# Two graph layers over 100,000 nodes: new instruction orders and lags in both node passes, the gate product shared by GpSimd and VectorE, deeper rings, a smaller selection matrix

## The chip, the core and the metric

The kernel runs on one core of a Trainium2 chip. The core has TensorE (PE, with its weight load shown apart as PEld), VectorE (DVE), ScalarE (ACT), GpSimd (POOL) and SyncE (SP), and DMA queues that SP, POOL and ACT issue into. The metric is the device time of one execution in microseconds (us), and lower is better. Three executions of the kernel before gave a median of 2495.47 us, from 2494.39 to 2495.85.

## The reference

`x` holds N = 100000 nodes of 128 numbers; `src`, `dst` and `edge_type_8` name E = 25000 edges, sorted by `dst`. There are two layers, each behind a layernorm and a relu and each added to what came in:

```
h = relu(layernorm(x))                      # layer 0: attention, 4 heads x 32
x = x + GAT(h @ W, softmax over the edges into a node and its self loop) + bias
h = relu(layernorm(x))                      # layer 1: typed messages and a GRU
m = segment_sum((h[src] @ message_W[type] + message_b[type]), dst)
r, z = sigmoid(gi_r + gh_r), sigmoid(gi_z + gh_z)   # gi = m @ w_ih.T + b, gh = h @ w_hh.T + b
n = tanh(gi_n + r * gh_n)
x = x + (1 - z) * n + z * h
```

For a node without an edge, `m` is zero and the attention has only the self loop, so its result is its own row through `W`, and its GRU needs no message.

## The kernel before

The nodes are 196 chunks of 512 rows, the edges 49 chunks of 512, and 7 edge chunks make a batch. Four stages follow each other, with a barrier of all engines between them.

The **setup** loads weights, turns the edge lists into index columns and builds constants. One of these is `choose` [112, 28, 128], which POOL sets to zero (L370) and then selects (L386). Times a matrix of per-edge weights it spreads one edge tile's four head weights over 128 rows on TensorE.

The **first node pass** takes each chunk as if no edge led to it. SP loads it (L529), DVE takes its statistics (`stats_0`, L588), ACT the square root (`deviation`, L671, once for four chunks, a quad) and the normalisation (`norm_0`, L679). PE transposes it (`tr_0`, L707), ACT applies the relu (`relu_0`, L687), and PE adds bias and multiplies by `W` (`w_mm`, L716 and L719). DVE adds the input row (`add_x1`, L652) and takes the statistics of the sum (`stats_1`, L596), ACT keeps the values (`keep_values`, L694), and SP stores a record of 544 KB per chunk (L538) to `half_rows`. Beside that POOL fills a table `home`: ten initial pieces (`set_home`, L542, SP's DMA of what POOL counts at L555), then 196 indirect scatters (L562), 196 indirect gathers (L568) and a copy (L572).

The **second node pass** does the GRU of every node: load (L829), norms (ACT L1096), transposes (PE L1146), relu (ACT L1105), gates R, N and Z (PE L1153, L1156, L1159), sigmoids (ACT L1112, L1119), `reset_gate` (DVE L890), tanh (ACT L1123), `h_minus_n` (DVE L896), `z_times` (POOL L870), `mix` (DVE L900), a transpose back (PE L1166), `add_out` (DVE L907) and a store (SP L837). Interleaved with it is the attention of the edges: POOL gathers two rows per edge tile (L860, L863), DVE forms logits and works a softmax for each batch (the `chain` steps), weights the values (`scale` L1024, `accumulate` L1034), adds (`add_edges` L1041) and takes statistics, whose variance (`edge_variance`, DVE L1068) goes to POOL for the power -1/2 (`edge_root`, L877), then back to DVE (`edge_shift`, L1073 and L1074).

The **edge pass** multiplies messages by eight typed matrices (PE L1433), runs the GRU of the nodes with edges and scatters the rows to `out`.

The order on every engine is written by hand. Each engine calls `walk` with stages, and a stage's body `n` is emitted at its beat, stages of the same beat in the order in which they are listed:

```
for beat in range(beats):
    for i, (at, count, body) in enumerate(stages):
        while nxt[i] < count and at(nxt[i]) <= beat:
            body(nxt[i])
            nxt[i] += 1
```

`lag(k)` puts chunk n at beat n+k, `per_quad(k)` quad q at 4q+k, and `value_beat`, `chain`, `logit_beat` and `gather_beat` map edge work to beats. Beats don't bind the engines to each other; semaphores do. Inside an engine the order is fixed, so an instruction that waits holds all behind it.

Of the kernel before, what the change touches and what calls it, by code (L numbers as in the profile page):

```python
# [28 lines left out]
LANES = HEADS * BT  # L29
WCOLS = F + 2 * HEADS  # L30
# [36 lines left out]
def build(nc, x, src, dst, etype, W, att_src, att_dst, bias, msg_W, msg_b, w_ih, w_hh, b_ih, b_hh, out):  # L67
# [26 lines left out]
    with ExitStack() as ctx:  # L94
# [43 lines left out]
        msgW_sb = sb("msgW_sb", [F, ETYPES, F])  # L138
# [4 lines left out]
        choose = sb("choose", [LANES, BT, F])  # L143
# [4 lines left out]
        with ExitStack() as ectx:  # L148
            def tmp(name, shape, dt=F32):
# [32 lines left out]
                     (msgW_sb[:, :, :], msg_W.rearrange("t k o -> k t o")),  # L182
# [83 lines left out]
            with ExitStack() as fctx:  # L266
# [82 lines left out]
            consts, headmask, attblk, wt_ps, wt_sb, log_ps, parts, typed, keep_landed, reached, reach_ps = map(  # L349
                new_sem, "consts headmask attblk wt_ps wt_sb log_ps parts typed keep_landed reached reach_ps".split())  # L350
            with nc.Block() as block:
                @block.sync
                def _(sp):
# [8 lines left out]
                    for h in range(HEADS):  # L362
                        sp.dma_start(KEEP[h * BT:(h + 1) * BT, :, :], e_keep.rearrange("(b t p) -> t b p", b=BATCHES, p=ROWS)).then_inc(keep_landed, 16)

                @block.gpsimd
                def _(pool):
# [19 lines left out]
                    pool.affine_select(out=v, in_=v, compare_op=ALU.not_equal, fill=1.0, base=0,  # L386
                                       pattern=[[-1, BT], [-BT, HEADS], [0, C]], channel_multiplier=1)
# [91 lines left out]
        with ExitStack() as nctx:  # L479
# [41 lines left out]
            with nc.Block() as block:  # L521
                @block.sync
                def _(sp):
# [21 lines left out]
                    walk(NODE_CHUNKS + 30, (lag(6), 10, set_home), (lag(0), NODE_CHUNKS, load), (lag(26), NODE_CHUNKS, store))  # L545
# [29 lines left out]
                def _(dve):  # L575
# [79 lines left out]
                    def keep_norm(q):  # L655
# [3 lines left out]
                    walk(NODE_CHUNKS + 40, (lag(18), NODE_CHUNKS, add_x1), (per_quad(11), QUADS + LATE, sum_halves),  # L659
                         (per_quad(13), QUADS + LATE, first_root), (lag(19), NODE_CHUNKS, stats_1), (per_quad(11), QUADS + LATE, square),  # L660
                         (per_quad(13), QUADS + LATE, half_root), (lag(6), NODE_CHUNKS, stats_0), (per_quad(11), QUADS + LATE, variance),
                         (per_quad(13), QUADS + LATE, correction),
                         (per_quad(14), QUADS + LATE, root), (per_quad(15), QUADS + LATE, shift), (per_quad(16 + 4 * LATE), QUADS, keep_norm))

                @block.scalar
                def _(act):
# [22 lines left out]
                    def keep_values(c):  # L689
                        q = c // QUAD  # L690
                        act.wait_ge(x1, c + 1)
                        if q >= 4 and c % QUAD == 0:
# [4 lines left out]
                    walk(NODE_CHUNKS + 40, (lag(19), NODE_CHUNKS, keep_values), (per_quad(12), QUADS + LATE, deviation),  # L697
                         (lag(16), NODE_CHUNKS, norm_0), (lag(17), NODE_CHUNKS, relu_0))

                @block.tensor  # L700
                def _(pe):
# [21 lines left out]
                    walk(NODE_CHUNKS + 40, (lag(17), NODE_CHUNKS, w_mm), (lag(16), NODE_CHUNKS, tr_0))  # L723
# [6 lines left out]
        XDEEP = 13  # L730
# [5 lines left out]
        with ExitStack() as gctx:  # L736
# [3 lines left out]
            def sem(name):  # L740
# [13 lines left out]
            norm, tr, relu, gate_r, gate_z, gate_n, r_ready, z_ready, nt, nn, diff, zdiff, summed, trd, outsum = map(  # L754
                sem, "norm tr relu gate_r gate_z gate_n r_ready z_ready nt nn diff zdiff summed trd outsum".split())
# [3 lines left out]
            LOG = ring("gLOG", 2, [ROWS, 2, HEADS, BT])  # L759
# [30 lines left out]
            RS = ring("gRS", 2, small)  # L790
# [29 lines left out]
            with nc.Block() as block:  # L820
                @block.sync
                def _(sp):
# [21 lines left out]
                    walk(BEATS, (lag(0), NODE_CHUNKS, load), (lag(13), NODE_CHUNKS, store), (value_beat(5), EDGE_CHUNKS, store_edges))  # L844
# [6 lines left out]
                def _(pool):  # L851
# [15 lines left out]
                    def z_times(c):  # L867
                        pool.wait_ge(diff, c + 1)
                        pool.wait_ge(z_ready, c + 1)
                        pool.tensor_tensor(D[c % 3][:, :], Z[c % 2][:, :], D[c % 3][:, :], ALU.mult).then_inc(zdiff, 1)  # L870

                    def edge_root(g):
                        b = g % 2
                        pool.wait_ge(eve, g + 1)
                        if g >= 2:
                            pool.wait_ge(enb, g - 1)
                        pool.tensor_tensor(RS[b][:, :], VE[b][:, :], minus_half[:, :], ALU.pow).then_inc(erstd, 1)  # L877

                    pool.memset(MC[0][:, :, 0:1], 0.0)
                    pool.memset(SC[0][:, :, 0:1], 0.0).then_inc(cleared, 1)  # L880
                    walk(BEATS, (lag(8), NODE_CHUNKS, z_times), (value_beat(3), EDGE_CHUNKS, edge_root), (gather_beat, EDGE_TILES, gather))

                @block.vector
                def _(dve):
                    def reset_gate(c):
                        dve.wait_ge(gate_n, c + 1)
                        dve.wait_ge(r_ready, c + 1)
                        if c >= 3:
                            dve.wait_ge(summed, c - 2)
                        dve.scalar_tensor_tensor(NN[c % 3][:, :], P_N[:, :], bhh[:, 2:3], R[c % 2][:, :], ALU.add, ALU.mult).then_inc(nt, 1)  # L890

# [340 lines left out]
        with ExitStack() as mctx:  # L1232
# [31 lines left out]
            with nc.Block() as block:  # L1264
# [153 lines left out]
                def _(pe):  # L1418
# [66 lines left out]
```

## Time and profile before

| what | us |
|---|---|
| median of three executions | 2495.47 |
| the profiled execution: its own time | 2485.55 |
| the profiled execution: its span in the trace | 2483.8 |
| setup | 0 to 53.8 |
| first node pass | 53.8 to 732.0 |
| second node pass | 732.0 to 1755.9 |
| edge pass | 1755.9 to 2483.8 |

The stages are read from the first instruction of each: SP's first load of the first pass stands at 53.8, its first load of the second at 731.98. The profiled execution is 9.9 us shorter than the median; its span and its own time differ by 1.75 us. Busy times and shares of an engine are those of a window, and the granted clock (PEclk) is 1.00 at 2.4 GHz and 0.50 at 1.2 GHz.

### The profile page before, as it was taken

To read this page: it belongs to the slowest core of one execution; us is meant where nothing else is said; L and a number is where in the kernel's file an instruction comes from. 1 tells how busy PE (TensorE), PEld (TensorE's weight loads), DVE (VectorE), ACT (ScalarE), POOL (GpSimd) and SP (SyncE) were. 2 spreads that over 40 slices of the span, in tenths; PEclk is the share of its full clock that TensorE was granted. 3 is DMA by queue.
4 is the path that set the end of the run, shared out by engine and by line. 5 is a ranking of instruction groups with operands and counts; after the bars stand their busy time and mean duration, and the time that the engine had idled before them with its cause. 6 is when DMAs were issued, how large, how long until landed. Compare 5 with 4: busy or idle time off the path is not lost. (4 is left out here: it accounts for less than half of the span.)

```text
span 2483.8 us, 35326 instructions
## 1 busy us (share of the span) xinstructions
PE 2080.8 (84%) x8381; PEld 1228.0 (49%) x8381; DVE 1878.3 (76%) x5050; ACT 1629.0 (66%) x3505; POOL 1766.2 (71%) x1454
## 2 busy tenths in 40 slices
PE   1678788888847798888888888899599999999995
PEld 0566566666633355454545445555244444444442
DVE  5578877777745688888888888898477777777773
ACT  0588887878857887878787878888344444444441
POOL 2677777776018888888888887633668888888885
PEclk9987886766779998989999989999799999999997
DMA  2677877777665565556565555543523333333320
GB/s 71 190 270 266 268 268 247 260 254 252 242 253 150 155 165 161 160 153 171 155 175 157 166 163 148 163 130 108 153 80 84 92 90 92 92 96 92 89 59 30
DMA packets 302032, 395.59 MB, mean 159 GB/s; under 512 B 38210, under 2 KB 197798, under 8 KB 301826
## 3 DMA queue, kind: packets, MB, share of 16 engines
q1 hardware_dynamic: 257926, 324.38, 40.9%
q0 software_dynamic: 40768, 67.94, 11.4%
q8 instruction: 71, 1.16, 0.2%
q10 hardware_dynamic: 3132, 1.00, 0.2%
q14 instruction: 135, 1.11, 0.1%
HBM read 200.50 MB, written 195.46 MB: 159 GB/s over the span
## 5 line engine op out<-in xcount | busy, mean ns | idle before, releaser
L719 PE MATMUL nP_W<-W_all,nHT 128*128 128x136 f32 x1568 | 316.6, 361 | 106.5 <-ACT nHT L687 95.0
L870 POOL TENSOR_TENSOR gD<-gZ,gD 128x512 f32<-128x512 f32 x196 | 261.8, 1336 | 139.2 <-DVE gD L896 135.7
L719 PEld LDWEIGHTS nP_W<-W_all,nHT 128*128 128x128 f32 x1568 | 266.7, 249 | 184.5 <-ACT nHT L687 183.9
L1311 POOL DMA_INDIRECT out<-mOUT,end_idx x196 | 286.8, 1463 | 84.3 <-issue 57.0
L1433 PE MATMUL mP<-mHM,msgW_sb 128*128 128x512 f32 x784 | 346.2, 594 | 0.0
L1301 POOL DMA_INDIRECT mXS<-half_rows,src_home x196 | 286.6, 1462 | 70.0 <-issue 58.5
L1096 ACT ACTIVATE gHN<-gXR 128x128 f32<-128x128 f32 x784 | 321.1, 484 | 18.7 <-DMA gXR<-half_rows 18.7
L679 ACT ACTIVATE nHN<-nX,nRN 128x128 f32<-128x128 f32 x784 | 321.4, 486 | 0.0
L860 POOL DMA_INDIRECT gVS<-half_rows,src_half x196 | 244.2, 1246 | 38.0 <-issue 37.1
L863 POOL DMA_INDIRECT gDR<-half_rows,dst_idx x196 | 217.7, 1110 | 59.7 <-issue 58.8
L1332 DVE SCALAR_TENSOR_TENSOR mHM<-mTYPE,mHS 128x512 f32<-128x512 int32 x392 | 239.5, 674 | 9.5 <-ACT mHS L1396 9.5
L568 POOL DMA_INDIRECT nHOMES<-home,src_idx x196 | 195.9, 1000 | 66.5 <-issue 63.2
L1156 PE MATMUL gP<-gHT,whh_T 128*128 128x512 f32 x392 | 219.4, 643 | 26.0 <-DVE gNN L890 25.3
L562 POOL DMA_INDIRECT home<-nVALUE,end_idx x196 | 191.2, 975 | 69.9 <-issue 69.9
L652 DVE TENSOR_TENSOR nREC<-nP_W,nX 128x512 f32<-128x512 f32 x196 | 135.0, 689 | 139.8 <-PE nP_W L719 139.0
L1123 ACT ACTIVATE gNN<-gNN,bih 128x512 f32<-128x512 f32 x196 | 141.2, 720 | 136.0 <-DVE gNN L890 135.4
L1433 PEld LDWEIGHTS mP<-mHM,msgW_sb 128*128 128x128 f32 x784 | 146.0, 191 | 166.1 <-issue 159.1
L1153 PE MATMUL gP<-gHT,whh_T 128*128 128x512 f32 x392 | 214.6, 631 | 0.0
L900 DVE TENSOR_TENSOR gD<-gD,gNN 128x512 f32<-128x512 f32 x196 | 134.0, 684 | 104.9 <-POOL gD L870 104.7
L1159 PE MATMUL gP<-gHT,whh_T 128*128 128x512 f32 x392 | 209.6, 617 | 0.0
L1396 ACT ACTIVATE mHS<-mP 128x512 f32<-128x512 f32 x49 | 29.3, 597 | 262.9 <-PE mP L1425 262.9
L588 DVE BATCH_NORM_STATS2 nST<-nX 128x6 f32<-128x128 f32 x784 | 168.4, 277 | 19.0 <-DMA nX<-in_x 19.0
(226 smaller groups left out, 4365.3 us busy)
## 6 DMA issues: line engine op xcount, KB each, us to landing
half_rows<-nREC SPq DMA_DIRECT2D x196, 544.0 KB
gXR<-half_rows SPq DMA_DIRECT2D x196, 260.0 KB, 4.5
nX<-in_x SPq DMA_DIRECT2D x196, 256.0 KB, 2.9
out<-gOUT SPq DMA_DIRECT2D x196, 256.0 KB, 4.0
half_rows<-gXE SPq DMA_DIRECT2D x49, 272.0 KB
mXD<-half_rows SPq DMA_DIRECT2D x49, 260.0 KB, 4.1
mTYPE<-e_type SPq DMA_DIRECT2D x49, 256.0 KB, 3.1
mKP<-e_keep SPq DMA_DIRECT2D x49, 256.0 KB, 3.5
```

Source lines behind the costliest of these rows:

```text
L679: i = act.activation(HN[c % 2][:, j, :], X[c % 16][:, j, :], ACT.Identity, bias=RN[q % 2][:, 0, c % QUAD, j, 1:2], scale=RN[q % 2][:, 0, c ...
L719: i = pe.matmul(P[:, j // 2, j % 2 * WCOLS:(j % 2 + 1) * WCOLS], HT[c % 2][:, j * ROWS:(j + 1) * ROWS], W_all[:, :], start=False, stop=(j ...
L860: pool.indirect_dma_start(out=VS[b][:, j, :], out_offset=None, in_=node_halves, in_offset=bass.IndirectOffsetOnAxis(ap=src_half[:, t:t + 1 ...
L863: pool.indirect_dma_start(out=DR[b][:, j, :], out_offset=None, in_=table, in_offset=bass.IndirectOffsetOnAxis(ap=dst_idx[:, t:t + 1], axis=0),
L870: pool.tensor_tensor(D[c % 3][:, :], Z[c % 2][:, :], D[c % 3][:, :], ALU.mult).then_inc(zdiff, 1)
L1096: i = act.activation(HN[c % 2][:, j, :], XR[c % XDEEP][:, j, 0:F], ACT.Identity, bias=XR[c % XDEEP][:, j, F + 1:F + 2], scale=XR[c % XDEEP ...
L1153: pe.matmul(P_R[:, :], whh_T[:, 0, :], HT[c % 4][:, :], start=True, stop=True).then_inc(gate_r, 1)
L1156: pe.matmul(P_N[:, :], whh_T[:, 2, :], HT[c % 4][:, :], start=True, stop=True).then_inc(gate_n, 1)
L1301: pool.indirect_dma_start(out=XS[b][:, j, :], out_offset=None, in_=half_rows, in_offset=bass.IndirectOffsetOnAxis(ap=src_home[:, t:t + 1], ...
L1311: pool.indirect_dma_start(out=out, out_offset=bass.IndirectOffsetOnAxis(ap=end_idx[:, t:t + 1], axis=0), in_=OUT[b][:, j, :], in_offset=No ...
L1332: dve.scalar_tensor_tensor(HM[ETYPES * b + t][:, :], TYPE[k][:, :], float(t), HS[c % 3][:, :], ALU.is_equal, ALU.mult).then_inc(masked, 1)
L1433: pe.matmul(P_M[:, :], msgW_sb[:, t, :], HM[ETYPES * (c % 2) + t][:, :], start=(t == 0), stop=False).then_inc(msg_used, 1)
```

## The change

It rewrites the stages of both node passes. Some stages take other lags, and nearly all lists have another order. In the first pass:

```
# SP
-walk(NODE_CHUNKS + 30, (lag(6), 10, set_home), (lag(0), NODE_CHUNKS, load), (lag(26), NODE_CHUNKS, store))
+walk(NODE_CHUNKS + 30, (lag(26), NODE_CHUNKS, store), (lag(0), NODE_CHUNKS, load), (lag(10), 10, set_home))
# DVE
...
-     (per_quad(13), QUADS + LATE, half_root), (lag(6), NODE_CHUNKS, stats_0), (per_quad(11), QUADS + LATE, variance),
...
+walk(NODE_CHUNKS + 40, (per_quad(30), QUADS, keep_norm), (lag(9), NODE_CHUNKS, stats_0), (per_quad(14), QUADS + LATE, first_root), (lag(19), NODE_CHUNKS, add_x1),
...
# ACT
-walk(NODE_CHUNKS + 40, (lag(19), NODE_CHUNKS, keep_values), (per_quad(12), QUADS + LATE, deviation),
-     (lag(16), NODE_CHUNKS, norm_0), (lag(17), NODE_CHUNKS, relu_0))
+walk(NODE_CHUNKS + 40, (lag(20), NODE_CHUNKS, keep_values), (lag(17), NODE_CHUNKS, relu_0), (per_quad(13), QUADS + LATE, deviation), (lag(15), NODE_CHUNKS, norm_0))
# PE
-walk(NODE_CHUNKS + 40, (lag(17), NODE_CHUNKS, w_mm), (lag(16), NODE_CHUNKS, tr_0))
+walk(NODE_CHUNKS + 40, (lag(16), NODE_CHUNKS, tr_0), (lag(17), NODE_CHUNKS, w_mm))
```

In the second pass `z_times` of the even chunks stays on POOL and that of the odd ones goes to DVE; rings are deeper (XR 13 to 15, NN and D 3 to 4); the relu waits for `gate_z` in place of `gate_n`; POOL's `edge_root` writes straight into XE, so that DVE's copy at L1073 and the tile RS go:

```
-walk(BEATS, (lag(8), NODE_CHUNKS, z_times), (value_beat(3), EDGE_CHUNKS, edge_root), (gather_beat, EDGE_TILES, gather))
+walk(BEATS, (late(6, ON_POOL), len(ON_POOL), z_times), (gather_beat, EDGE_TILES, gather), (value_beat(2), EDGE_CHUNKS, edge_root))
...
+    def z_times(k):
+        c = ON_DVE[k]
+        dve.wait_ge(diff, c + 1)
+        dve.wait_ge(z_ready, c + 1)
+        dve.tensor_tensor(D[c % D_DEEP][:, :], Z[c % Z_DEEP][:, :], D[c % D_DEEP][:, :], ALU.mult).then_inc(zdiff_dve, 1)
...
-walk(BEATS, (lag(11), NODE_CHUNKS, add_out), (lag(9), NODE_CHUNKS, mix),
...
-     (value_beat(0), EDGE_CHUNKS, scale), (value_beat(3), EDGE_CHUNKS, edge_variance),
...
+walk(BEATS, (late(9, ON_DVE), len(ON_DVE), z_times), (value_beat(4), EDGE_CHUNKS, edge_sums), (lag(12), NODE_CHUNKS, add_out),
+     (value_beat(5), EDGE_CHUNKS, edge_variance), (chain(5), BATCHES, keep_omega), (lag(10), NODE_CHUNKS, mix), (lag(8), NODE_CHUNKS, h_minus_n),
...
-     act.wait_ge(zdiff, c - 1)
+     if c - Z_DEEP in ON_POOL:
+         act.wait_ge(zdiff_pool, up_to(ON_POOL, c - Z_DEEP))
+     elif c >= Z_DEEP:
+         act.wait_ge(zdiff_dve, up_to(ON_DVE, c - Z_DEEP))
```

ACT's list of the second pass puts `norms` first and `tanhs` second; PE's puts `transposes` first and `tr_out` (lag 10 to 11) last; SP's puts the stores of edges first, then `store` (lag 13 to 11), then `load`.

`choose` shrinks to [112, 8, 128] (`GROUP` is 8, `GROUP_LANES` 32) by ordering the 112 lanes as (tile, head), so that a spread uses 32 rows (16 in the last group) of it instead of 112. The tables of the softmax follow that order:

```
-choose = sb("choose", [LANES, BT, F])
+choose = sb("choose", [LANES, GROUP, F])
...
-    i = pe.matmul(P_B[:, j * ROWS:(j + 1) * ROWS], choose[:, g % BATCH * TILES + j, :], RHO[b % 2][:, :], start=True, stop=True)
+    t = g % BATCH * TILES + j
+    k = slice(t // GROUP * GROUP_LANES, min(LANES, (t // GROUP + 1) * GROUP_LANES))
+    i = pe.matmul(P_B[:, j * ROWS:(j + 1) * ROWS], choose[k, t % GROUP, :], RHO[b % 2][k, :], start=True, stop=True)
```

POOL's one select of 3584 columns becomes four of 1024. The 512 KB of message weights are no longer loaded in the setup, but by ACT's queue at the start of the edge pass, and PE's first message waits for them.

Three places show the new orders. On PE, at the start of the first pass (nP_T and nP_W are PSUM, nHN the normalised chunk, nHT its relu), before:

```order
L707 MATMUL nP_T0<-ident,nHN0 128x128 x4
L716 MATMUL nP_W0<-bias_parts,ones_bf 128x272 x2
L719 MATMUL nP_W0<-W_all,nHT0 128x136 x4
L707 MATMUL nP_T1<-ident,nHN1 128x128 x4
L716 MATMUL nP_W1<-bias_parts,ones_bf 128x272 x2
L719 MATMUL nP_W1<-W_all,nHT1 128x136 x4
```

and with the change:

```order
L708 MATMUL nP_T0<-ident,nHN0 128x128 x4
L708 MATMUL nP_T1<-ident,nHN1 128x128 x4
L717 MATMUL nP_W0<-bias_parts,ones_bf 128x272 x2
L720 MATMUL nP_W0<-W_all,nHT0 128x136 x4
L708 MATMUL nP_T0<-ident,nHN0 128x128 x4
L717 MATMUL nP_W1<-bias_parts,ones_bf 128x272 x2
L720 MATMUL nP_W1<-W_all,nHT1 128x136 x4
```

A chunk's transposes now stand ahead of the product of the chunk before it. On POOL, in the second pass (gVS and gDR are the gathered rows, gD and gZ the operands of the gate product), before:

```order
L870 TENSOR_TENSOR gD0<-gZ1,gD0 128x512
L877 TENSOR_TENSOR gRS1<-gVE1,minus_half 128x4
L860 DMA gVS3<-half_rows,src_half 128x136
L863 DMA gDR3<-half_rows,dst_idx 128x272
L870 TENSOR_TENSOR gD1<-gZ0,gD1 128x512
L860 DMA gVS3<-half_rows,src_half 128x136
L863 DMA gDR3<-half_rows,dst_idx 128x272
```

and with the change:

```order
L885 TENSOR_TENSOR gD2<-gZ0,gD2 128x512
L874 DMA gVS3<-half_rows,src_half 128x136
L877 DMA gDR3<-half_rows,dst_idx 128x272
L890 TENSOR_TENSOR gXE1<-gVE1,minus_half 128x4
L874 DMA gVS3<-half_rows,src_half 128x136
L877 DMA gDR3<-half_rows,dst_idx 128x272
L885 TENSOR_TENSOR gD0<-gZ0,gD0 128x512
```

One gate product stands there for two to three pairs of gathers, where it was one for one or two.

## Rows read from the trace of the kernel before

**Rows 1.** The page, part 1: busy us of each engine, share of the span, instructions.

```profile
PE 2080.8 (84%) x8381; PEld 1228.0 (49%) x8381; DVE 1878.3 (76%) x5050; ACT 1629.0 (66%) x3505; POOL 1766.2 (71%) x1454
```

**Rows 2.** Windows: length, busy of PE, PEld, DVE, ACT, POOL; clock; DMA share; GB/s.

```profile
53.80:732.00 678.20, 528.79 (x2744) 402.17 (x2744) 504.46 (x2339) 518.52 (x1229) 409.78 (x405) 0.78 0.75 252
410.00:425.00 15.00, 14.50 (x58) 11.12 (x58) 10.32 (x50) 10.80 (x26) 11.52 (x12) 0.50 0.69 226
430.00:450.00 20.00, 14.73 (x108) 11.26 (x107) 17.95 (x85) 17.81 (x45) 15.20 (x16) 1.00 0.88 292
```

**Rows 3.** Timeline, first pass, low clock: start, us, engine, line, [idle before <-releaser].

```profile
407.00 2.18 PE L719 MATMUL nP_W<-W_all,nHT 128*128 128x136 f32 x8
...
408.97 1.06 PE L707 MATMUL nP_T<-ident,nHN 128*128 128x128 f32 x4
...
410.07 0.60 ACT L687 ACTIVATE nHT<-nP_T 128x512 f32<-128x512 f32 x1 [1.08 <-PE nP_T L707]
...
410.72 2.18 PE L719 MATMUL nP_W<-W_all,nHT 128*128 128x136 f32 x8
```

**Rows 4.** The same, a stretch at the full clock.

```profile
434.29 1.19 PE L719 MATMUL nP_W<-W_all,nHT 128*128 128x136 f32 x8 [0.56 <-ACT nHT L687]
...
436.82 1.19 PE L719 MATMUL nP_W<-W_all,nHT 128*128 128x136 f32 x8 [0.56 <-ACT nHT L687]
...
438.37 0.23 ACT L671 ACTIVATE nSD<-nVE 128x32 f32<-128x32 f32 x1 [1.09 <-DVE nVE L618]
...
440.67 1.19 PE L719 MATMUL nP_W<-W_all,nHT 128*128 128x136 f32 x8 [1.89 <-ACT nHT L687]
```

**Rows 5.** Timelines of POOL and SP: first scatter, copy, last stores of the first pass.

```profile
96.35 1.15 POOL L562 DMA_INDIRECT home<-nVALUE,end_idx  x1 [5.95 <-issue]
...
617.48 0.52 POOL L572 COPY src_home<-nHOMES 128x196 int32<-128x196 int32 x1 [3.58 <-DMA nHOMES<-home,src_idx]
...
711.59 16.87 SPq L538 DMA_DIRECT2D half_rows<-nREC  x12
```

**Rows 6.** Windows of the second pass, early, middle and late.

```profile
740.00:890.00 150.00, 121.05 (x438) 63.01 (x438) 91.89 (x184) 121.04 (x246) 127.05 (x107) 0.93 0.57 158
890.00:1600.00 710.00, 609.78 (x2579) 356.95 (x2579) 605.82 (x1387) 562.04 (x1137) 587.55 (x485) 0.94 0.58 163
1600.00:1737.00 137.00, 123.36 (x547) 71.52 (x545) 124.11 (x275) 116.76 (x240) 49.17 (x38) 0.99 0.43 119
```

**Rows 7.** The same windows, relu L1105 alone, one a chunk: ACT's busy us (count).

```profile
740.00:890.00 150.00, 17.76 (x31) 0.93 0.57 158
890.00:1600.00 710.00, 78.97 (x136) 0.94 0.58 163
1600.00:1737.00 137.00, 17.16 (x29) 0.99 0.43 119
```

**Rows 8.** Lines, 1000 to 1600: count, busy us, mean ns, idle before and releasers.

```profile
L860 POOL DMA_INDIRECT gVS<-half_rows,src_half x130 | 159.0, 1223 | 24.4 <-issue 23.6 <-ACT gZ L1119 0.5
L870 POOL TENSOR_TENSOR gD<-gZ,gD 128x512 f32<-128x512 f32 x116 | 154.3, 1331 | 41.5 <-DVE gD L896 38.9
L863 POOL DMA_INDIRECT gDR<-half_rows,dst_idx x130 | 148.8, 1144 | 39.6 <-issue 39.0 <-ACT gZ L1119 0.6
L896 DVE TENSOR_TENSOR gD<-gHT,gNN 128x512 f32<-128x512 f32 x115 | 78.3, 681 | 0.0
L1068 DVE SCALAR_TENSOR_TENSOR gVE<-gSS,gQQ 128x4 f32<-128x4 f32 x34 | 29.7, 874 | 0.5
L1073 DVE COPY gXE<-gRS 128x4 f32<-128x4 f32 x34 | 12.5, 369 | 0.0
```

**Rows 9.** The page, part 6: a DMA issue, and its median us to landing.

```profile
gDR<-half_rows,dst_idx POOLq DMA_INDIRECT x196, 4.0
```

**Rows 10.** Timelines of DVE in the setup and of PE in the edge pass.

```profile
31.65 4.10 DVE L395 CAST near_f<-near_i 98x512 f32<-98x512 int32 x1 [0.89 <-DMA near_i<-e_dst]
...
1777.46 2.76 PE L1433 MATMUL mP<-mHM,msgW_sb 128*128 128x512 f32 x3
```

More of the change, by code:

```diff
@@ L385, in _ @@
                     v = choose[:, :, :].rearrange("k t (h c) -> k t h c", h=HEADS)
-                    pool.affine_select(out=v, in_=v, compare_op=ALU.not_equal, fill=1.0, base=0,
-                                       pattern=[[-1, BT], [-BT, HEADS], [0, C]], channel_multiplier=1)
+                    for i in range(-(-LANES // GROUP_LANES)):
+                        if i:
+                            pool.wait_ge(chosen_set, i)
+                        pool.affine_select(out=v, in_=v, compare_op=ALU.not_equal, fill=1.0, base=-GROUP_LANES * i,
+                                           pattern=[[-HEADS, GROUP], [-1, HEADS], [0, C]], channel_multiplier=1).then_inc(chosen_set, 1)
                 @block.vector
@@ L729, in build, with up_to @@
         SPAN = 24
-        XDEEP = 13
+        XDEEP = 15
+        HT_DEEP, NN_DEEP, D_DEEP, R_DEEP, Z_DEEP = 4, 4, 4, 2, 2
+        ON_POOL = [c for c in range(NODE_CHUNKS) if c % 2 == 0]
+        ON_DVE = [c for c in range(NODE_CHUNKS) if c not in ON_POOL]
+        def up_to(chunks, c):
+            return sum(n <= c for n in chunks)
         def batch_beats(k, base):
@@ L798, in build, with late @@
                 sem, "scaled scaled_tr spread rb acc acc_tr xe ebn esums esquared eve erstd enb".split())
+            def late(k, chunks):
+                return lambda n: chunks[n] + k
             def gather_beat(t):
@@ L842, in store_edges @@
                         sp.dma_start(edge_rows(g), XE[g % 2][:, :, :]).then_inc(xe_stored[g % 2], 16)
-                    walk(BEATS, (lag(0), NODE_CHUNKS, load), (lag(13), NODE_CHUNKS, store), (value_beat(5), EDGE_CHUNKS, store_edges))
+                    walk(BEATS, (value_beat(6), EDGE_CHUNKS, store_edges), (lag(11), NODE_CHUNKS, store), (lag(0), NODE_CHUNKS, load))
                     for i, s in enumerate(out_stored):
@@ L943, in carry_max @@
                             dve.wait_ge(carry_mm, b)
-                        last = P_S[0:1, 256:256 + LANES].rearrange("p (h t) -> p h t", h=HEADS)
-                        cut = tile_cut[:, b, :].rearrange("p (h t) -> p h t", h=HEADS)
+                        last = P_S[0:1, 256:256 + LANES].rearrange("p (t h) -> p h t", h=HEADS)
+                        cut = tile_cut[:, b, :].rearrange("p (t h) -> p h t", h=HEADS)
                         m = MC[b % 2]
@@ L1182, in max_in @@
                         pe.wait_ge(max_row, b + 1)
-                        pe.matmul(P_S[0:LANES, 384:385], MROW[:, :, :].rearrange("p h t -> p (h t)"), one[:, :], start=True, stop=True).then_inc(carry_mm, 1)
+                        pe.matmul(P_S[0:LANES, 384:385], MROW[:, :, :].rearrange("p t h -> p (t h)"), one[:, :], start=True, stop=True).then_inc(carry_mm, 1)
                     def last_sum(b):
@@ L1192, in sum_in @@
                         pe.wait_ge(sum_row, b + 1)
-                        pe.matmul(P_S[0:LANES, 384:385], SROW[:, :, :].rearrange("p h t -> p (h t)"), one[:, :], start=True, stop=True).then_inc(sum_mm, 1)
+                        pe.matmul(P_S[0:LANES, 384:385], SROW[:, :, :].rearrange("p t h -> p (t h)"), one[:, :], start=True, stop=True).then_inc(sum_mm, 1)
                     def omega_cols(b):
```

154 lines of the change are left out of this document (76 added, 78 removed).

## The prediction

> **What bounds the kernel now.** I read the page first, then windows by stage, then timelines. The page says little: PE is busy for 84% of the span and no engine for more [rows 1], but the four stages have different limits.
>
> In the first node pass the windows show the clock alternating between two levels. At the low level (0.50, 1.2 GHz) PE is busy 14.50 of 15 us; at the full one (1.00, 2.4 GHz) it is busy 14.73 of 20, DVE 17.95 and ACT 17.81 [rows 2]. The timeline shows a loop through two engines in both. PE multiplies chunk c by W (2.18), transposes c+1 (1.06), ACT's relu waits for that (1.08) and takes 0.60, and only then can PE multiply again: one chunk in 410.72 - 407.00 = 3.72 us [rows 3]. At the full clock the loop takes 436.82 - 434.29 = 2.53 us three times; the fourth time ACT first waits 1.09 us for DVE's variance, PE then waits 1.89, and the chunk takes 440.67 - 436.82 = 3.85 [rows 4]. A quad is 3 x 2.53 + 3.85 = 11.44, so 2.86 a chunk. The pass's mean clock of 0.78 [rows 2] means 56% of its time at the full level (0.56 x 1.00 + 0.44 x 0.50), so a chunk takes 1 / (0.56 / 2.86 + 0.44 / 3.72) = 3.18 on average, 196 of them 623 us; the other 55 of the pass's 678 are filling and draining, 16.87 of them SP's last stores [rows 5].
>
> POOL's own chain in this pass is done earlier: it begins to scatter at 96.35 and its last copy ends at 617.48 + 0.52 = 618.0 [rows 5]. It hides behind the nodes by 114 us.
>
> In the second node pass the middle window has 136 chunks in 710 us, 5.22 each [rows 7]. There POOL is busy 587.55 / 136 = 4.32 a chunk [rows 6], and its indirect DMAs add (23.6 + 39.0) / 116 = 0.54 of issue time, so 4.86. What is left is mostly its wait for the difference from DVE: 38.9 / 116 = 0.34 [rows 8]. POOL is the bound. DVE has 605.82 / 136 = 4.45, PE 4.48, ACT 4.13 [rows 6]. Early, 31 chunks take 4.84 each, POOL again (127.05 / 31 = 4.10 and the issues). Late, without gathers, a chunk takes some 4.7, with DVE busy 124.11 of 137 [rows 6, 7].
>
> **The change, part by part.**
>
> *First pass.* PE now transposes c+1 ahead of the product of c, so ACT's relu of c+1 runs beside that product and the loop is cut. ACT's square root stands later and DVE's quad steps are spread, so the wait of 1.09 should go. What then bounds a full-clock chunk is ACT itself: the cycle of 2.53 in which it had no idle time, plus a quarter of the 0.23 square root, 2.59 [rows 4]. DVE's 17.95 us in 20 held seven chunks (20 / 2.86), 2.56 each [rows 2]. I take 2.65, 0.06 above ACT. The floor is 2.59, the ceiling the present 2.86. Does the clock hold? Nothing in the trace shows this order. For it: PE would be busy 14.73 / 7 = 2.10 of 2.65, 79% where it is 74% in the full-clock stretch now [rows 2], and in the second pass 81% goes with a clock of 0.93 [rows 6]. Against it: at the low level PE is busy 97% and the level stays. I take the full clock and price the rest as a rival. Then the nodes end at 51.3 (the start, below) + 55 + 196 x 2.65 = 625. DMA must move 800 KB in 2.65 us, 302 GB/s; it moved 292 at a share of 0.88 [rows 2], so there is room, little of it.
>
> POOL's chain comes out close to that. SP now issues eleven loads before its first piece of `home` instead of six; five loads of 256 KB at 292 GB/s are 4.4 us later. 618.0 + 4.4, less 2.5 for the setup, is 620. So the second pass begins at about 625 instead of 732: **-107**. Ends: -112, where POOL's chain takes over, and -38 (rival A).
>
> *Setup.* While POOL selects in `choose`, DVE's cast of 512 columns takes 4.10 us [rows 10], far more than the 0.68 that a floating-point instruction of 512 columns takes in [rows 8]; POOL's clearing and selecting hold it, I think. POOL now clears 1024 columns instead of 3584; four selects of 1024 are no less work than one of 3584. I take 2.5 off (it is in the 51.3 and the 620 above), between 0 and 4. The missing 512 KB load only takes traffic away.
>
> *Second pass.* Half the gate products leave POOL: 1.331 / 2 = 0.67, so 4.86 falls to 4.19. DVE gains half of a two-operand instruction, which by [rows 8] takes 0.681 on DVE: +0.34. It loses the copy, 12.5 / 116 = 0.11, and perhaps half of what L1068 is held (0.874 on average for an instruction with 4 columns): 0.10. So DVE is at 4.45 + 0.13 = 4.58, PE stays at 4.48, and the bound moves from POOL to DVE and PE together. No chain reaches its busiest engine's sum: the late window, DVE-bound now, has 4.72 (137 / 29) for 4.28, 10% more [rows 6, 7]. With 10% the middle chunk takes 5.0, with none 4.6; I take 4.8, between, since deeper rings and longer lags (the mix comes two beats after the difference, not one) should take some of the waits. 136 x (5.22 - 4.8) = 57. Early there is less edge work on DVE (91.89 / 31 = 2.96), so POOL's 0.67 counts: 4.84 to about 4.35, 31 x 0.49 = 15. Late: DVE gains 0.34 and loses 0.2 of 4.28 and stays near 4.7: 0. Together **-72**, from -35 (5.0 in the middle, 10 early, 5 lost late) to -104 (4.6 and 20 early).
>
> Two rows speak on whether DVE's new products stay at 0.681. L1068 averages 874 ns with 4 columns and L1073 369 with as many [rows 8], so some short instructions of DVE are held while POOL works. But L896, with two operands from SBUF too, averages 681 although POOL's products fill 154 of those 600 us [rows 8]. I take 0.681; were each new product to wait out one of POOL's, it would be rival B. The Trainium skill (SBUF — State Buffer, Who interferes with whom) speaks against the change here: a DVE instruction with two SBUF inputs contends with a GpSimd instruction that reads SBUF, and the one that comes second is blocked fully. L1068 agrees with that, L896 doesn't show it.
>
> *Message weights.* 512 KB at the edge pass's start; the first message is at 1777.46, 21 us after the pass begins [rows 10], and 512 KB at 292 GB/s is 2 us. Hidden; 0, at most +1.
>
> *Smaller spreads.* As many matmuls of as many columns, so 0.
>
> **Sum.** -107 - 72 = -179. The profiled execution's 2485.55 becomes 2307; it stands 9.9 us below the median, so against 2495.47 I say **2316**.
>
> **Rivals.**
> A. *The clock keeps its mix in the first pass.* PE at the low clock is then the bound with its own work, 14.50 / 15 x 3.72 = 3.60, so 1 / (0.56 / 2.65 + 0.44 / 3.60) = 3.00 a chunk: 51.3 + 55 + 588 = 694, a gain of 38 instead of 107: 2385. For it: the mean of 0.78 over the whole pass, and 97% busy at the low level without a rise [rows 2]. Against it: 0.93 and 0.94 in the second pass [rows 6]. If the clock stayed low throughout, 196 x 3.60 = 706, the pass would end at 812, 80 later than now, and the kernel come out near 2495 - 72 + 80 = 2503, no gain.
> B. *DVE is held by POOL.* Each of its 98 products waits out one of POOL's, 1.33 us [rows 8]: 98 x 1.33 = 130, more than the 72, so that the middle stays at about 5.2 a chunk, and what remains is the first pass and 10 of the early chunks: 2495 - 117 = 2378. For it L1068, against it L896. A new order in which DVE waits more would look the same. It is the Trainium skill's rule of the shared port (same section).
> C. *Slower.* POOL's `edge_root` now stands at value beat 2, and the variance that it reads at value beat 5. POOL waits there until it is three beats behind DVE, with gathers and gate products queued behind it. It decides from the point where that lag and a gather's landing, 4.0 us [rows 9], exceed the four beats between gather and logit: then the logits wait, and with them all of DVE. Three beats of 4.8 and 4.0 are 18.4 of 19.2 us, so it is close. If each of the 49 edge chunks paid one landing, 49 x 4.0 = 196: 2508. Against it: POOL, at 4.19 a beat, catches up 0.6 in each.
> D. *The second pass does better*, 4.6 a chunk in the middle: 2495 - 107 - 104 = 2284.
>
> **How the numbers follow.** Forecast 0.55, A 0.15 (and 0.03 for the low clock throughout), B 0.12, D 0.10, C 0.05. The range goes from D, less 14 for the bounds of the setup and the first pass, to A and 5 more: 2270 to 2390. It leaves out C, the low clock throughout and some of D and A. About 0.2%, 5 us, is what a measurement can tell from no change. All cases but C and the low clock throughout are faster by more: 0.92. The low clock's 2503 is uncertain by some 10, so 0.02 of it goes to the same and 0.01, with C, to slower: 0.06.
>
> **What would show it.** Right: the second pass's first load near 625, with POOL's copy and the last stores ending close together; granted clock over 0.95 in the first pass; W products 2.6 us apart without a wait for the relu; 4.8 us between relus in the middle of the second pass with DVE over 93% busy and POOL waiting. Wrong: stretches at 0.50 with products 3.6 apart (A); POOL's `edge_root` waiting long for the variance and the logits for gathers (C); gate products on DVE well over 0.68 us (B).

## The result and the profile after

The changed kernel takes 2299.98 us (median of four, 2298.04 to 2305.92), and the kernel before, run with it, 2494.93. The ratio is 0.9239, with a 95% interval of 0.9193 to 0.9284. The forecast was 2316, within 2270 to 2390. Its profiled execution, the slowest of the four, took 2305.92 with a span of 2304.0, which stands against 2485.55 and 2483.8: 179.6 us less, where the sum of the prediction said 179. That closeness is in part luck: by medians the gain is 195, since the profiled execution of the kernel before stood 9.9 below its median and this one stands 5.9 above. How much of the rest was earned is what follows.

The page of the changed kernel, parts 1 and 2:

```profile
PE 1963.7 (85%) x8381; PEld 1114.7 (48%) x8381; DVE 1928.8 (84%) x5099; ACT 1627.3 (71%) x3505; POOL 1671.8 (73%) x1359
PEclk9999999999589999999999999997999999999997
```

Against [rows 1] DVE is the only engine whose busy time rose, 1878.3 to 1928.8. Apart from the last slice, the clock now dips only where one pass hands over to the next: in two slices between the node passes and in one ahead of the edge pass. The stages are read from the timeline, SP's first loads and POOL's last copy:

```profile
49.88 3.21 SPq L532 DMA_DIRECT2D nX<-in_x  x7
...
589.47 0.32 SPq L541 DMA_DIRECT2D half_rows<-nREC  x1
...
620.60 0.50 POOL L575 COPY src_home<-nHOMES 128x196 int32<-128x196 int32 x1 [1.90 <-DMA nHOMES<-home,src_idx]
...
628.95 8.94 SPq L843 DMA_DIRECT2D gXR<-half_rows  x11
...
1571.17 1.48 SPq L1292 DMA_DIRECT2D mXD<-half_rows  x3
```

| stage | before | after | difference | forecast |
|---|---|---|---|---|
| setup and first node pass, to the second's start | 732.0 | 628.95 | -103.0 | -107 |
| of it the setup | 53.8 | 49.9 | -3.9 | -2.5 |
| second node pass | 1023.9 | 942.2 | -81.7 | -72 |
| edge pass | 727.9 | 732.8 | +4.9 | 0 |

The edge pass took 727.0 to 731.5 in the kernels below that leave it as changed, against 727.9 before, so its 4.9 is taken as scatter.

In the first pass the last stores are issued at 589.47, POOL's copy ends at 621.10, and 7.85 us later the second pass begins. The nodes are no longer the bound; in [rows 5] they ran 114 us longer than POOL. A window of that pass, and the only waits of ACT for DVE or of PE for ACT's norm in it (us, times, longest):

```profile
150.00:550.00 400.00, 335.62 (x2156) 233.76 (x2154) 394.44 (x1808) 397.72 (x963) 294.58 (x298) 1.00 0.90 322
PE nP_T L708 <- ACT nHN L681: 64.7, 154, 0.8
ACT nSD L673 <- DVE nVE L621: 0.5, 2, 0.3
```

The clock is 1.00 in this window where [rows 2] had stretches at 0.50, ACT is busy 397.72 of 400, and its wait for the variance, 1.09 a time in [rows 4], has shrunk to 0.5 us in all. PE's longest wait is 0.8. ACT's own timeline gives the pace of a quad, from one copy of values to the fourth after it:

```profile
430.21 0.60 ACT L696 ACTIVATE nREC<-nP_W 128x544 f32<-128x544 f32 x1
...
438.89 0.23 ACT L673 ACTIVATE nSD<-nVE 128x32 f32<-128x32 f32 x1
...
440.57 0.60 ACT L696 ACTIVATE nREC<-nP_W 128x544 f32<-128x544 f32 x1
```

That is 10.36 us, 2.59 a chunk: the floor that the prediction named.

In the second pass the windows (all engines, then the relu alone, one a chunk) answer to [rows 6, 7]:

```profile
780.00:1400.00 620.00, 558.38 (x2409) 322.24 (x2407) 595.46 (x1338) 533.58 (x1065) 486.28 (x399) 0.97 0.62 176
1400.00:1545.00 145.00, 138.66 (x626) 82.63 (x626) 142.85 (x317) 136.11 (x276) 49.98 (x36) 0.99 0.50 144
...
780.00:1400.00 620.00, 74.17 (x127) 0.97 0.62 176
1400.00:1545.00 145.00, 19.03 (x33) 0.99 0.50 144
```

In the middle a chunk takes 620 / 127 = 4.88 instead of 5.22, with DVE busy 595.46 of 620, 4.69 a chunk; late it takes 4.39. DVE is the bound, as forecast. But 4.69 is more than the forecast 4.58. Lines of DVE and POOL in that window show why:

```profile
L915 DVE TENSOR_TENSOR gD<-gZ,gD 128x512 f32<-128x512 f32 x64 | 43.2, 675 | 0.0
L1046 DVE TENSOR_TENSOR gVS<-gVS,gOMEGA 128x512 f32<-128x512 f32 x37 | 37.2, 1006 | 0.0
L939 DVE TENSOR_TENSOR gLOG<-gVS,gDR 128x16 f32<-128x16 f32 x37 | 18.9, 510 | 19.2 <-DMA gDR<-half_rows,dst_idx 19.2
L958 DVE TENSOR_TENSOR gTOP<-gL 112x128 f32<-112x128 f32 x5 | 9.8, 1955 | 0.2
L1090 DVE SCALAR_TENSOR_TENSOR gVE<-gSS,gQQ 128x4 f32<-128x4 f32 x37 | 5.6, 152 | 0.0
...
L890 POOL TENSOR_TENSOR gXE<-gVE,minus_half 128x4 f32<-128x4 f32 x37 | 57.0, 1540 | 12.7 <-DVE gVE L1090 12.1
```

The variance, 874 ns in [rows 8], now takes 152, and DVE's new products (L915) take 675. Other two-operand instructions are long instead: the weighting L1046 with 1006 for an instruction as large as L915, the logits L939 with 510, a maximum L958 with 1955. So DVE is still held, that is, it stands in the middle of an instruction while POOL works, but at other instructions.

### The profile page after: what moved, and what is told of

Its sections match the earlier page's. It is cut to its first block and busy times, and to the rows that moved or that the text cites. A ratio compares the mean times of both kernels' runs of the same rounds, so it can differ in the third digit from the quotient of the medians.

```text
span 2304.0 us, 35234 instructions
## 1 busy us (share of the span) xinstructions
PE 1963.7 (85%) x8381; PEld 1114.7 (48%) x8381; DVE 1928.8 (84%) x5099; ACT 1627.3 (71%) x3505; POOL 1671.8 (73%) x1359
## 5 line engine op out<-in xcount | busy, mean ns | idle before, releaser
L1456 PE MATMUL mP<-mHM,mW 128*128 128x512 f32 x784 | 345.2, 593 | 0.0
L720 PE MATMUL nP_W<-W_all,nHT 128*128 128x136 f32 x1568 | 237.0, 294 | 0.0
L1456 PEld LDWEIGHTS mP<-mHM,mW 128*128 128x128 f32 x784 | 145.7, 191 | 165.4 <-issue 157.5
L720 PEld LDWEIGHTS nP_W<-W_all,nHT 128*128 128x128 f32 x1568 | 197.2, 192 | 57.5 <-ACT nHT L689 54.4
L1171 PE MATMUL gP<-gHT,whh_T 128*128 128x512 f32 x392 | 212.6, 625 | 0.0
L1174 PE MATMUL gP<-gHT,whh_T 128*128 128x512 f32 x392 | 211.4, 622 | 0.9 <-DVE gNN L903 0.9
L708 PE MATMUL nP_T<-ident,nHN 128*128 128x128 f32 x784 | 130.5, 290 | 92.5 <-ACT nHN L681 92.5
L885 POOL TENSOR_TENSOR gD<-gZ,gD 128x512 f32<-128x512 f32 x98 | 129.7, 1323 | 107.0 <-DVE gD L909 100.7
L1177 PE MATMUL gP<-gHT,whh_T 128*128 128x512 f32 x392 | 201.2, 595 | 0.0
L1164 PE MATMUL gP<-ident,gHN 128*128 128x128 f32 x784 | 123.0, 281 | 67.7 <-ACT gHN L1115 62.2
L1362 DVE TENSOR_TENSOR_SCAN mMS<-mKP,mMS,mP 128x512 f32<-128x512 f32 x48 | 61.4, 1280 | 135.6 <-PE mP L1458 135.5
L599 DVE BATCH_NORM_STATS2 nST<-nREC 128x6 f32<-128x128 f32 x784 | 170.3, 279 | 1.9 <-issue 0.2
```

The source lines that it names most:

```text
L720: i = pe.matmul(P[:, j // 2, j % 2 * WCOLS:(j % 2 + 1) * WCOLS], HT[c % 2][:, j * ROWS:(j + 1) * ROWS], W_all[:, :], start=False, stop=(j ...
L1171: pe.matmul(P_R[:, :], whh_T[:, 0, :], HT[c % HT_DEEP][:, :], start=True, stop=True).then_inc(gate_r, 1)
L1174: pe.matmul(P_N[:, :], whh_T[:, 2, :], HT[c % HT_DEEP][:, :], start=True, stop=True).then_inc(gate_n, 1)
L1177: pe.matmul(P_Z[:, :], whh_T[:, 1, :], HT[c % HT_DEEP][:, :], start=True, stop=True).then_inc(gate_z, 1)
L1456: pe.matmul(P_M[:, :], msgW_sb[:, t, :], HM[ETYPES * (c % 2) + t][:, :], start=(t == 0), stop=False).then_inc(msg_used, 1)
```

## The experiments

Ratios are against the kernel before, run beside each. The medians of before were 2492.0, 2486.8, 2487.6 and 2487.0 in the four groups.

### First pass: is it PE's order?

```
-walk(NODE_CHUNKS + 40, (lag(16), NODE_CHUNKS, tr_0), (lag(17), NODE_CHUNKS, w_mm))
+walk(NODE_CHUNKS + 40, (lag(17), NODE_CHUNKS, w_mm), (lag(16), NODE_CHUNKS, tr_0))
```

on the changed kernel: 

> The changed kernel with one list undone: PE in the first node pass multiplies chunk c ahead of transposing c+1 again. Theory (the order on PE frees the pass: the relu leaves the loop, PE has no long gap and the clock stays high): the loop is back, 2.53 us a chunk at best and 3.7 in stretches at the low clock, nodes end 60 to 110 us later than POOL's chain lets the pass end now, total 2350 to 2400. Rival (the new order on ACT and DVE, with the square root later and no wait for the variance, is what frees it): at 2.55 to 2.65 a chunk the nodes still end before POOL's chain, total within 10 us of 2300.

And the opposite edit on the kernel before: 

> The kernel before with that one list changed: PE in the first node pass transposes c+1 ahead of the product of c. Theory: most of the first pass's gain by itself. The wait for the variance stays once a quad, so 2.6 to 2.9 us a chunk at a clock over 0.9; the pass ends at 625 to 680 instead of 732, total 2395 to 2445. Rival (ACT's and DVE's orders are what counts): 3.0 to 3.2 a chunk with stretches at the low clock, total over 2465.

Undone in the changed kernel it cost nothing that can be measured: 2305.91 (0.9239, 0.9212 to 0.9266). Alone in the kernel before it gave 11 us: 2480.92 (0.9953, 0.9926 to 0.9980). The same window in the kernel before, with PE's order undone and with it alone, and the wait of the last for the variance:

```profile
150.00:550.00 400.00, 331.95 (x1724) 252.29 (x1723) 311.57 (x1446) 323.55 (x768) 297.08 (x301) 0.74 0.77 258
...
150.00:550.00 400.00, 310.47 (x2156) 233.36 (x2155) 394.37 (x1809) 397.84 (x964) 295.10 (x297) 1.00 0.90 321
...
150.00:550.00 400.00, 303.45 (x1751) 223.39 (x1750) 315.07 (x1468) 328.23 (x781) 296.41 (x300) 0.88 0.79 263
...
ACT nSD L671 <- DVE nVE L618: 45.3, 31, 1.6
```

PE's instructions count the pace, 14 a chunk. With the order undone they are 2156 in 400 us, as many as in the change, so the unchanged total doesn't hide a slower pace. With the order alone the clock rose from 0.74 to 0.88, and the pace hardly did: 1751 after 1724. ACT now waits longer for the variance, up to 1.6 us a time. The theory of the prediction, that the relu's place in PE's loop holds the pass, falls. So does the idea that a higher clock would speed it up by itself.

### First pass: whose wait?

ACT's root alone, in the kernel before (`deviation` from `per_quad(12)` to `per_quad(13)`): 

> The kernel before with one number changed: ACT's square root of a quad at beat 4q+13 instead of 4q+12. New theory, after PE's order turned out not to matter (ACT waits once a quad for DVE's variance; that is the long gap in PE's work, and with it the clock falls and the relu loop becomes the bound): the wait goes, the clock stays over 0.95, the nodes take 2.6 us each, the first pass ends with POOL's chain at about 630, total 2385 to 2400. Rival 1 (the norms standing two chunks ahead of the relu matter): little, total over 2460. Rival 2 (DVE's order matters: the wait only moves, to DVE's reciprocal that needs the root): 2.8 to 3.1 a chunk, total 2420 to 2480.

DVE's whole list alone: 

> The kernel before with DVE's list of the first node pass as in the change, ACT and PE as before. New theory (the place of ACT's root against DVE's variance decides): the variance now stands a beat later than the root, so ACT waits longer than 1.1 us a quad; no gain, total 2480 to 2540. Rival 2 (DVE's order is what frees the pass): total 2385 to 2420.

ACT's whole list alone: 

> The kernel before with ACT's list of the first node pass as in the change (norms at lag 15, relu ahead of them, root at 4q+13, values at lag 20), DVE and PE as before. New theory: as with the root alone, total 2385 to 2400. Rival 1 (the norms' lead matters): the same here, but not with the root alone. Rival 2 (DVE's order): over 2460.

They took 2482.80 (0.9985, 0.9960 to 1.0009), 2524.60 (1.0154, 1.0107 to 1.0200) and 2527.29 (1.0159, 1.0115 to 1.0203). The new theory forecast the second and missed the other two by over 80 us, and neither rival fits all three. The first changes nothing that can be measured, and the lists of DVE and of ACT, which the change needs together, are each a loss alone. The waits tell why; the three rows are from the three kernels in this order, 150 to 550 us:

```profile
ACT nHN L679 <- DVE nRN L645: 35.1, 31, 1.3
```

```profile
ACT nSD L670 <- DVE nVE L618: 51.8, 29, 1.9
```

```profile
ACT nHN L679 <- DVE nRN L645: 58.8, 29, 2.2
```

In each of them ACT still waits for DVE about once a quad; with the root later, the wait has moved from the root to the norm. Counting beats gives a reason. Before, DVE's beat b begins with the addition of chunk b-18, which needs PE's product of beat b-1, which needs the relu at the end of ACT's beat b-1. DVE's quad steps of beat b stand behind that addition. ACT's root (beat 4q+12) needs DVE's beat 4q+11, its norm (beat 4q+16) DVE's beat 4q+15. From the relu that releases DVE to the norm or root that needs DVE there is one beat of ACT, 2.5 us, and the values' copy, 0.6; the way round through PE's product and DVE's beat is about a microsecond longer. The quad of [rows 4] shows both ways, from the relu to the copy and from the relu to the variance:

```profile
433.65 0.58 ACT L687 ACTIVATE nHT<-nP_T 128x512 f32<-128x512 f32 x1
...
435.53 0.69 DVE L652 TENSOR_TENSOR nREC<-nP_W,nX 128x512 f32<-128x512 f32 x1 [0.17 <-PE nP_W L719]
...
436.65 0.62 ACT L694 ACTIVATE nREC<-nP_W 128x544 f32<-128x544 f32 x1
...
438.16 0.17 DVE L618 SCALAR_TENSOR_TENSOR nVE<-nSS,nQQ 128x32 f32<-128x32 f32 x1
```

The relu ends at 434.23. ACT is through with the copy at 437.27, and the variance is there at 438.33, 1.06 us later. It is a ring of three engines, closed too early. The norm hangs on the same ring, which is why a later root only moved the wait. DVE's new list alone has the variance at 4q+13 for a root at 4q+12, a whole beat of ACT less. ACT's new list alone has the norm at the very beat of its shift, with one beat of ACT between relu and norm and no copy behind it; there DVE also waits for ACT's later root, 0.9 us a quad. For this third kernel the count gives the direction and not all of the 2.2 us.

If this holds, one more beat between the product and the addition is enough, with no order changed:

```
-(lag(18), NODE_CHUNKS, add_x1)
+(lag(19), NODE_CHUNKS, add_x1)
...
-(lag(19), NODE_CHUNKS, keep_values)
+(lag(20), NODE_CHUNKS, keep_values)
```

> The kernel before with two numbers changed in the first node pass: DVE adds the product to x at lag 19 instead of 18, and ACT keeps the values at lag 20 instead of 19, as in the change; the orders of the lists, the roots and PE stay as before. Theory (a ring through three engines sets the pass: DVE's quad steps stand behind an addition that waits for PE's product, PE for ACT's relu, ACT's root and norm for DVE's quad steps; the ring is closed one ACT beat of 2.5 us too early, and waits 1.1 us once a quad): one beat more is enough, the waits go, the clock stays near 1.00, the pass ends with POOL's chain at 629, total 2380 to 2400. Rival (it needs the new orders within the beats too): a wait stays in every quad, total over 2440.

It took 2380.97 (0.9569, 0.9542 to 0.9597). Its window and its first load of the second pass:

```profile
150.00:550.00 400.00, 307.59 (x2196) 235.19 (x2194) 395.14 (x1843) 400.00 (x980) 294.88 (x300) 1.00 0.97 328
...
626.19 36.02 SPq L829 DMA_DIRECT2D gXR<-half_rows  x14
```

ACT is busy for all of 400 us, the clock is 1.00, and the second pass begins at 626.19, 2.8 us earlier than in the change. Two numbers do what four lists do. PE is busy 307.59 of 400 here, in its old order, and waits 0.7 us at most. In the window, PE's longest wait is 1.9 to 2.8 us in the five kernels whose clock averages 0.74 to 0.88 (the kernel before, PE's order, the root, DVE's list and ACT's list alone), and 0.7 to 1.0 in the three at 1.00 (the change, the change with PE's order undone, and this one). The low clock goes with the long waits; no run here varies one without the other.

### What bounds the first pass now

The last 32 gathers of `home` go to the end of the second pass, in the changed kernel:

```
-    for t in range(EDGE_TILES):
+    for t in range(EDGE_TILES - HELD):
...
-    walk(BEATS, ..., (value_beat(2), EDGE_CHUNKS, edge_root))
+    walk(BEATS, ..., (value_beat(2), EDGE_CHUNKS, edge_root), (lambda t: 170 + t, HELD, find_home))
```

> The changed kernel with the last 32 of POOL's 196 gathers from the table of homes moved out of the first node pass to the end of the second, one a beat from beat 170 on, where POOL has idle time. Theory (POOL's chain bounds the first pass now, nodes and their stores are done by about 600): the second pass begins 25 to 35 us earlier than at 629, the tail pays less than 10 back, total 2265 to 2285. Rival 1 (the pass's end hangs on something else): no earlier start, total near 2300. Rival 2 (gathers in the tail hold VectorE, which is busy for 98% of it): the tail gets up to 40 us longer, total near 2300 or over, with an earlier start all the same.

2280.85 (0.9136, 0.9108 to 0.9164). The timeline of SP:

```profile
574.02 16.73 SPq L543 DMA_DIRECT2D half_rows<-nREC  x11
594.26 1.29 SPq L845 DMA_DIRECT2D gXR<-half_rows  x2
...
1552.76 1.48 SPq L1302 DMA_DIRECT2D mXD<-half_rows  x3
```

The pass begins 34.7 us earlier, now right behind the stores: POOL's chain was the bound. The second pass pays 16 back (958.5 instead of 942.2), so part of rival 2 is there too.

### Second pass: what the gate products cost where

All on POOL (`ON_POOL` is every chunk): 

> The changed kernel with every gate product on POOL, all else as changed. Theory (half the products leaving POOL moved the bound): POOL is the bound again at 5.1 to 5.3 us a chunk in the middle of the second pass instead of 4.88, DVE has idle time, total 2340 to 2370. Rival (deeper rings, longer lags and the new order gave the pass's gain, and the split only moved work): 4.8 to 4.95 a chunk, total within 10 us of 2300.

All on DVE (`ON_POOL` is empty): 

> The changed kernel with every gate product on DVE, none on POOL. Theory (POOL's product holds the two-operand instruction of DVE that comes next, up to 1.3 us, so half a product on POOL costs DVE part of what it saves): DVE gains 0.34 us of work a chunk and loses its holds of about 0.3, 4.6 to 4.8 a chunk in the middle, total within 20 us of 2300. Rival (POOL's products are free to DVE, whose work is the bound): 4.69 + 0.34 = 5.0 a chunk, total 2345 to 2370.

All on POOL took 2344.86 (0.9395, 0.9368 to 0.9423), all on DVE 2278.28 (0.9160, 0.9119 to 0.9201), 22 us less than the change. With all on POOL a middle chunk takes 620 / 122 = 5.08, and DVE is busy 613.40 / 122 = 5.03 of it, though it has 0.34 less to do than in the change. Its timeline shows what that busy time is, and POOL's line the durations (min / median / max) of its product:

```profile
1200.82 2.42 DVE L922 TENSOR_TENSOR gD<-gD,gNN 128x512 f32<-128x512 f32 x1
1201.42 1.27 POOL L885 TENSOR_TENSOR gD<-gZ,gD 128x512 f32<-128x512 f32 x1
...
L885 POOL TENSOR_TENSOR gD<-gZ,gD x121: 1256/1271/1290, 781.6 to 1396.6; 128x512 f32<-128x512 f32 x121
...
L1046 DVE TENSOR_TENSOR gVS<-gVS,gOMEGA 128x512 f32<-128x512 f32 x36 | 58.9, 1636 | 0.0
```

DVE's addition is done at 1203.24, 0.55 us after POOL's product ends at 1202.69; it stood still beside it. POOL's product doesn't stretch in this kernel; in the kernel before the longest took 1.83 us, in the change 1.67. So the total is what the theory said, but only half for its reason: DVE has hardly any idle time. With all on DVE the same lines are:

```profile
L915 DVE TENSOR_TENSOR gD<-gZ,gD 128x512 f32<-128x512 f32 x132 | 88.8, 673 | 0.0
L1046 DVE TENSOR_TENSOR gVS<-gVS,gOMEGA 128x512 f32<-128x512 f32 x38 | 25.9, 681 | 0.0
L939 DVE TENSOR_TENSOR gLOG<-gVS,gDR 128x16 f32<-128x16 f32 x39 | 6.1, 157 | 0.0
...
L890 POOL TENSOR_TENSOR gXE<-gVE,minus_half 128x4 f32<-128x4 f32 x39 | 75.0, 1922 | 95.2 <-DVE gVE L1090 94.9
```

The holds are gone, 1006 to 681 and 510 to 157, and a chunk takes 620 / 132 = 4.70 with DVE busy 616.09 / 132 = 4.67: it does 0.34 us more work a chunk and is busy no longer. Now POOL's small root is the one that is long, 1922 ns where it took 1006 to 1067 in the kernel before. What follows the variance in DVE's list goes with that: here the mix and `h_minus_n`, both with two operands in SBUF, the memory of the tiles, and in the kernel before with its products on DVE (below) `reset_gate`, which reads PSUM; there the root takes 1036, though DVE is as good as always busy there too.

The Trainium skill (SBUF — State Buffer, Who interferes with whom) says that a DVE instruction with two SBUF inputs contends with a GpSimd instruction that reads SBUF, and that the order of issue decides which of the two blocks. These runs agree that they block each other, with 2.42 us for an addition of 0.68. The order they don't show: by the records the addition began 0.60 us ahead of the product and yet was the one that stood.

### Are order, lags and rings worth anything by themselves?

The products on DVE, in the kernel before and its own order: 

> The kernel before with all gate products on DVE at lag 9, ahead of the addition, all else as before. Theory (the split takes POOL off the bound and ends DVE's holds; new order, lags and rings give the rest): DVE gets 0.68 more a chunk and loses 0.2 of holds, 4.45 + 0.48 = 4.93, so 4.95 to 5.1 a chunk with its old order's waits, the second pass 15 to 40 us shorter, total 2445 to 2475. Rival (order, lags and rings do nothing, the products' place is all): 4.7 a chunk as in the changed kernel with all products on DVE, total 2405 to 2425.

2405.60 (0.9672, 0.9637 to 0.9708), the rival's number. The second pass of this kernel runs from 730.86 to 1675.03, 944.2 us, as long as the change's 942.2. A window of its middle, 146 chunks:

```profile
890.00:1600.00 710.00, 619.56 (x2787) 369.63 (x2786) 692.58 (x1655) 605.82 (x1230) 372.17 (x337) 0.98 0.61 170
```

DVE is busy 692.58 / 146 = 4.74 a chunk, 0.29 more than before for a product of 0.68. By passes, in us:

| second node pass | products on POOL | half and half | on DVE |
|---|---|---|---|
| order, lags and rings of before | 1023.9 | - | 944.2 |
| of the change | 987.4 | 942.2 | 919.4 |

The new order and rings are worth 36 beside POOL's products and 25 without them, and the place of the products 68 to 80.

Both small edits in the kernel before: 

> The kernel before with two small edits joined: the addition and the values one beat later in the first node pass, and every gate product on DVE in the second. Theory (these two do what the whole change does; the other orders, rings, the selection matrix and the weights' load are worth little): the gains of the two add, 2487.5 - 106.6 - 82 = 2299, between 2290 and 2310. Rival (the gains overlap, or the change's other parts are needed with them): 2320 or more.

2301.98 (0.9261, 0.9236 to 0.9287): two lags and one function moved to another engine give the change's time. The deeper rings, the smaller selection matrix, the later load of the weights and the other orders aren't needed for it.

### A version that beats both

> The changed kernel with two edits joined: every gate product on DVE, and the last 32 gathers of POOL's table moved to the end of the second node pass. Theory: both gains add up, since the gathers' price in the tail was holds beside POOL's products that are no longer there: 2278 - 35 = 2243, with up to 10 for the tail: 2240 to 2255. Rival (the gathers themselves hold DVE): 2260 or more.

2249.34 (0.9036, 0.9010 to 0.9061), 50.6 us less than the change. The second pass begins at 593.43 and ends at 1517.95, 924.5 us: the late gathers now cost 5 instead of 16, as the theory said.

## Why the prediction was right, and where it was not

**First pass.** The size was right (-103 for -107), the reason half wrong. The step "PE now transposes c+1 ahead of the product of c, so ... the loop is cut" failed: undone, it costs nothing, and by itself it leaves the pace. At the full clock the relu loop's 2.53 is no longer than ACT's own 2.53, so it was never the bound there; at the low clock it was, but the low clock shows only in the kernels with the wait once a quad. The step "the wait of 1.09 should go" was the one that carried the gain, and the prediction gave it half a sentence without counting what releases what. The bound on the nodes' pace that took over (2.59 on ACT, at full clock) was named rightly, and rival A's mix of clocks did not come.

**Where the pass ends.** Two terms were mis-sized and cancelled. The nodes were to end at 625; with POOL's last gathers moved away the second pass begins behind their stores at 594. The 55 us of filling and draining came as a remainder of an average and were really 594.3 - 49.9 - 196 x 2.59 = 37; the other 12 are the 0.06 a chunk on top of ACT. POOL's chain was to end at 620 and ended at 621.10, but the hand-over after it takes 7.85 us, and the text had dropped it. The 620 itself holds two misses that offset each other: the setup ended 3.9 earlier instead of 2.5, and from there to the copy's end POOL took 571.2 instead of 564.2, 7.0 more where 4.4 was forecast.

**Setup.** -3.9 for -2.5, and the hold of DVE is the smaller part of it. DVE's lines of the setup, before (the first two) and after:

```profile
16.25 0.56 DVE L234 CAST rows_f<-rows_i 98x768 f32<-98x768 int32 x1 [14.22 <-DMA rows_i<-in_edge_type]
...
26.84 3.59 DVE L391 CAST rows_f<-rows_i 98x768 f32<-98x768 int32 x1 [3.07 <-PEq L108]
...
13.72 0.56 DVE L234 CAST rows_f<-rows_i 98x768 f32<-98x768 int32 x1 [11.69 <-DMA rows_i<-in_edge_type]
...
24.35 1.46 DVE L394 CAST rows_f<-rows_i 98x768 f32<-98x768 int32 x1 [3.06 <-PEq L110]
24.41 0.97 POOL L370 MEMSET choose<- 112x1024 f32 x1
...
29.00 0.77 DVE L398 CAST near_f<-near_i 98x512 f32<-98x512 int32 x1 [2.86 <-DMA near_i<-e_dst]
29.81 1.37 DVE L401 TENSOR_TENSOR keep<-rows_f,near_f 98x256 f32<-98x256 f32 x1
31.11 1.50 DVE L402 TENSOR_TENSOR end_row<-rows_f,near_f 98x256 f32<-98x256 f32 x1
```

2.5 us are there before POOL touches `choose`: the edge types land earlier, and DVE begins that cast at 24.35 instead of 26.84. In the six kernels with the change's setup POOL begins that block at 24.0 to 25.0, in the eight with the old one at 25.8 to 26.8. Ahead of it the two setups differ by the 512 KB load alone, to which the prediction gave nothing; no run puts it back by itself. The other 1.4 come with the shorter work on `choose`: the casts take 1.46 and 0.77 instead of 3.59 and 4.10, but the two comparisons behind them now take 1.37 and 1.50 where they took 0.42 each.

**Second pass.** -82 for -72, again with misses that offset each other. With the prediction's counts of chunks, the middle at 4.88 for 4.8 gives 46 of the 57; the late part at 4.39 for 4.7 gives 10 instead of nothing, since DVE's idle time went there (142.85 of 145 busy); the rest, 26 instead of 15, is left for the start and the end. The move of the bound from POOL to DVE was right. The term "DVE is at 4.45 + 0.13" was not: it is 4.69, since the holds went on elsewhere. Rival B had the mechanism and the wrong victim: the new products are never held (692 ns at most), their neighbours are. The prediction charged DVE 0.34 for the products that it takes over and credited it 0.10 for the POOL products that go. With the orders of the change, the credit is 0.68 for the first half of them, twice the charge, and 0.36 for the second.

**Rival C** was close by its own count (its 2508 is 2512 by its own terms), and little came of it: POOL's root waits 12.1 us for the variance in 620, and the logits 19.2 for gathers, together 0.25 a chunk at most.

**Weights and spreads.** 0 in the passes, as forecast. A spread's matmul takes 283 ns in the middle of the second pass, where it took 275. The first message comes 1593.03 - 1571.17 = 21.9 us after the edge pass begins, 21.6 before.

## What to carry to other kernels

Before crediting a reordering, follow a recurring wait all the way round: which instruction released the engine that is late, and how many beats before the wait did that stand? If the ring is closed a microsecond too early, one more beat of lag can open it, and whole new lists may do no more. And when work is shared out between two engines that hold each other, price a product by what it stops on the other engine, not only by its own duration.

## What the runs showed that was not expected

A POOL product of 1.27 us cost DVE at least as much time as the 0.68 that DVE needs to do it. From half on POOL to none, DVE gains 0.34 us of work a chunk and its busy time goes from 4.69 to 4.67, so each product had held it for 0.7; from half to all it is 1.4. That price belongs to the orders of the change. With those of before, from all on POOL to none, DVE's busy time rises by 0.29 for 0.68 of work, so there each product had held it for 0.4.

From POOL's last copy of the first pass to the first instruction of the second it took 7.84 us with the copy ending at 621.10, 620.80 and 618.35, while the step out of the setup takes 0.8. What passes in it isn't settled; no run here took it apart.
